# Attention products in one-chunk statements among wide products, the range check inside the programs, the first layer norm by pairs

**Trace summary.** The page is one execution under the profiler, slowest core; times in us unless marked ns, Lnnn a source line. Parts: engine busy times, 40 slices in busy tenths (PEclk is TensorE's granted clock), DMA queues, the critical chain, the costliest instruction groups (busy, mean ns, idle before and its releaser), DMA issues.

```text
span 161.2 us, 4546 instructions; the slowest of 8 cores (154.8 to 161.2 us)
## 1 busy us (share of the span) xinstructions
PE 137.2 (85%) x1951; PEld 85.9 (53%) x1951; DVE 109.6 (68%) x245; ACT 68.5 (42%) x123; POOL 58.2 (36%) x57
## 2 busy tenths in 40 slices
PE   6969499999899987598995996999639999999920
PEld 2333256555365775384673784765434767455710
DVE  6873985949865999994776669914404298896550
ACT  3146248352568825113685223714415126254400
POOL 8500460454442603793310942002006543055200
PEclk9999969999999999869999699699996999999985
DMA  4998820000000000000000000000000000030030
GB/s 112 232 279 230 211 109 4 0 0 0 0 4 0 2 0 4 4 4 0 4 0 10 2 0 4 4 4 0 4 4 4 0 0 0 4 130 0 0 130 10
DMA packets 5047, 6.09 MB, mean 38 GB/s; under 512 B 416, under 2 KB 4256, under 8 KB 5024
## 3 DMA queue, kind: packets, MB, share of 16 engines
q1 hardware_dynamic: 5024, 5.77, 12.5%
HBM read 4.72 MB, written 1.05 MB: 36 GB/s over the span
## 4 chain that ended last, share of the span: by engine, by line
PE 47%; DVE 14%; issue 6%; ACT 3%; DVEq 0%; ACTq 0%
PE ps L1084 27%; PE ps L1160 5%; PE ps L1235 4%; PE ps L1293 4%; DVE kcum L786 2%; DVE xn L712 2%; PE ps L1274 2%; PE ps L1108 2%; DVE xr L751 2%; DVE scores L796 1%; PE ps L1320 1%; DVE elu_m L759 1%; DVE stats L688 1%; PE ps L1310 1%; DVE h L733 1%
## 5 line engine op out<-in xcount | busy, mean ns | idle before, releaser
L354 POOL TENSOR_TENSOR hT<-h,hT 128x512 f16<-128x512 f32 x22 | 25.8, 1178 | 50.8 <-ACT hT L453 50.8
L733 DVE SCALAR_TENSOR_TENSOR h<-ps,silu 128x512 f32<-128x512 f32 x24 | 16.5, 688 | 18.7 <-PE ps L1084 10.6
L1084 PE MATMUL ps<-xT,wg 128*128 128x512 f16 x96 | 26.4, 400 | 1.6 <-ACT xT L438 1.5
L1084 PE MATMUL ps<-xT,wu 128*128 128x512 f16 x96 | 24.7, 380 | 2.6 <-DVE h L733 2.6
L1160 PE MATMUL ps<-wd,hT 128*128 128x256 f16 x192 | 25.3, 285 | 0.0
L453 ACT ACTIVATE hT<-h 128x512 f16<-128x512 f32 x24 | 15.1, 628 | 21.3 <-DVE h L733 21.3
L445 ACT ACTIVATE silu<-ps 128x512 f32<-128x512 f32 x24 | 14.2, 591 | 20.8 <-PE ps L1084 20.8
L1160 PEld LDWEIGHTS ps<-wd,hT 128*128 128x128 f16 x192 | 19.5, 102 | 6.1 <-issue 1.1
L1084 PEld LDWEIGHTS ps<-xT,wg 128*128 128x128 f16 x96 | 9.0, 101 | 12.7 <-ACT silu L445 2.3
L1084 PEld LDWEIGHTS ps<-xT,wu 128*128 128x128 f16 x96 | 8.7, 98 | 12.9 <-DVE h L733 3.2
L1235 PE MATMUL ps<-qz,hT 32*64 32x128 f32 x256 | 12.0, 299 | 2.1 <-DVE scores L796 1.5
(11 more groups left out here) (114 smaller groups left out, 205.6 us busy)
## 6 DMA issues: line engine op xcount, KB each, us to landing
xin<-x SPq DMA_DIRECT2D x4, 256.0 KB, 7.8
out<-xr SPq DMA_DIRECT2D x4, 256.0 KB, 2.3
wd<-w_down SPq DMA_DIRECT2D x1, 768.0 KB, 12.3
wqkv<-w_qkv SPq DMA_DIRECT2D x1, 768.0 KB, 12.1
wg<-w_gate SPq DMA_DIRECT2D x1, 512.0 KB, 7.6
wu<-w_up SPq DMA_DIRECT2D x1, 512.0 KB, 8.7
wg<-w_gate SPq DMA_DIRECT2D x1, 256.0 KB, 5.2
wu<-w_up SPq DMA_DIRECT2D x1, 256.0 KB, 6.5
```

Source lines behind the costliest of these rows:

```text
L354: nc.gpsimd.tensor_tensor(hT16[:, s // KF, s % KF, 1, :], h32[:, n % 2, :], hT16[:, s // KF, s % KF, 0, :], ALU.subtract).then_inc(h_lo_do ...
L733: nc.vector.scalar_tensor_tensor(out=h32[:, n % 2, :] if split else hT[:, s // KF, s % KF, :], in0=ps[:, UP, :], scalar=W_SCALE * (H_UP if ...
L1084: last = nc.tensor.matmul(dst, stationary, moving, start=(i == 0), stop=(i == len(terms) - 1))
```

**Starting point.**

- median time, three runs: 163.05 us (161.66 to 165.37)
- the profiled execution: its time, its span: 163.05 us, 161.2 us
- spans of the 8 cores: 154.8 to 161.2 us, slowest core 1
- mean granted TensorE clock, core 1: 0.932
- PE busy: 137.2 us (85%), 1951 matmuls
- DVE busy: 109.6 us (68%)
- ACT busy: 68.5 us (42%)
- POOL busy: 58.2 us (36%)

**Computes.**

```python
def ffn(x):      # w_gate, w_up: (768, 256), w_down: (256, 768), integers -127..127, scaled by 1/127
    return (silu(x @ wg.T) * (x @ wu.T)) @ wd.T

def attention(x):                       # 16 heads of 16
    q, k, v = split(x @ qkv_w + qkv_b)
    q_prime, k_prime = elu(q) + 1.0, elu(k) + 1.0
    kv_cumsum = cumsum(einsum('bhld,bhle->bhlde', k_prime, v), axis=2)
    context = einsum('bhld,bhlde->bhle', q_prime, kv_cumsum)
    norm = einsum('bhld,bhld->bhl', q_prime, cumsum(k_prime, axis=2))
    return (context / (norm[..., None] + EPS)) @ out_w + out_b

x = x + 0.5 * ffn(layernorm(x))
x = x + attention(layernorm(x))
x = x + 0.5 * ffn(layernorm(x))
```

**Modification.**

- `key_values` and `past` take one chunk of 128 tokens per statement, `values` half a chunk (32 matmuls), `spread` half the chunks; the statements are placed anew among the projections and the gate and up products.
- The range check: the six `largest` reductions, which stood in part between the steps of the last feed-forward and ahead of the last residual, now all stand at the start of the second feed-forward; `count_hits` and `compare_with_limits` follow there. Each engine of the four compute engines loads the flag there too (`decision`) and branches on it at the end. SyncE loads it before its stores.
- The layer norm of the first half makes its statistics, its reciprocal root and its application by pairs of 128-token tiles, and the first gate and up products (step 0) run on 256 columns at a time.
- 17 dummy matmuls stand at the start instead of 26, and the 3 in the first feed-forward go. `masks` and the conversion of the down weights come later on DVE.
- A step's low part has a semaphore of its own where DVE makes it, and a step of `gate_times_up` waits for the low part of two steps before rather than one.

```diff
-WARM = (26, 3, 4, 4, 5, 4)
+WARM = 17
...
+        def decision(eng):
             eng.wait_ge(branch_ready, 1)
-            within_limits = eng.value_load(use_split[0:1, 0:1], min_val=0, max_val=1)
+            return eng.value_load(use_split[0:1, 0:1], min_val=0, max_val=1)
...
 # vector, program
-                ln_stats(xin[:, 0], ln + 1, x_loaded[0])
-                if split:
-                    masks()
-                ln_apply(xin[:, 0], ln + 1)
+                ln_stats(xin[:, 0], ln + 1, 0, x_loaded[0])
+                ln_stats(xin[:, 0], ln + 1, 1, x_loaded[0])
+                ln_apply(xin[:, 0], ln + 1, 0)
+                ln_apply(xin[:, 0], ln + 1, 1)
...
                 gate_times_up(split, b, 0)
+                gate_times_up(split, b, 1)
                 if split:
                     float16_of_down()
-                gate_times_up(split, b, 1)
...
                 q_or_k(b, 0, 0)
-                if split:
-                    largest(0, wg[:, :, :].bitcast(I32))
                 q_or_k(b, 0, 1)
...
                 lo_of_xt(split, 0, ln + 5, 1)
+                    largest(0, wg[:, :, :].bitcast(I32))
+                mask(b, 6)
+                    largest(1, wu[:, :, :].bitcast(I32))
+                    largest(2, wd[:, :, :].bitcast(I32))
                 gate_times_up(split, b, 12)
-                mask(b, 6)
+                    largest(3, wqkv[:, :, :])
                 mask(b, 7)
                 gate_times_up(split, b, 13)
+                    largest(NL - 1, bv[:, :])
+                    largest(4, wo[:, :, :]).then_inc(limits_ready, 1)
+                    hits_of_limits()
                 normalise(split, b, 4)
...
                 gate_times_up(split, b, 14)
+                    compare_with_limits()
+                    choice.append(decision(dve))
...
 # tensor, program, first half of the attention
-                past(b, 0)
-                score(b, 2, 0)
-                project_qk(split, b, 1, 0)
-                score(b, 2, 1)
-                project_qk(split, b, 1, 1)
-                denominators(split, b, 0)
-                score(b, 3, 0)
-                values(b, 0)
-                score(b, 3, 1)
-                project_qk(split, b, 1, 2)
-                project_qk(split, b, 1, 3)
-                spread(split, b, 0)
-                values(b, 1)
-                values(b, 2)
-                values(b, 3)
-                score(b, 4, 0)
+                key_values(b, 0, 1)
+                key_values(b, 0, 2)
+                key_values(b, 0, 3)
+                score(b, 2, 0)
+                project_qk(split, b, 1, 0)
+                project_qk(split, b, 1, 1)
+                score(b, 2, 1)
+                past(b, 0, 0)
+                past(b, 0, 1)
+                past(b, 0, 2)
+                past(b, 0, 3)
+                score(b, 3, 0)
+                denominators(split, b, 0)
+                values(b, 0, 0)
+                values(b, 0, 1)
+                values(b, 1, 0)
+                values(b, 1, 1)
+                project_qk(split, b, 1, 2)
+                project_qk(split, b, 1, 3)
+                score(b, 3, 1)
+                spread(split, b, 0, 0)
+                spread(split, b, 0, 1)
+                values(b, 2, 0)
+                values(b, 2, 1)
+                values(b, 3, 0)
+                score(b, 4, 0)
+                values(b, 3, 1)
...
 # tensor, program, end of the second half of the attention
-                gate_up(split, b, 14, (0,))
-                score(b, 7, 1)
-                values(b, 4)
-                values(b, 5)
-                values(b, 6)
-                values(b, 7)
-                gate_up(split, b, 14, (1,))
-                gate_up(split, b, 15, (0,))
-                down(split, b, 12)
-                output(split, b, 1, 0)
+                gate_up(split, b, 12, 0)
+                values(b, 4, 0)
+                values(b, 4, 1)
+                values(b, 5, 0)
+                values(b, 5, 1)
+                score(b, 7, 0)
+                gate_up(split, b, 12, 1)
+                gate_up(split, b, 13, 0)
+                score(b, 7, 1)
+                gate_up(split, b, 13, 1)
+                gate_up(split, b, 14, 0)
+                values(b, 6, 0)
+                values(b, 6, 1)
+                values(b, 7, 0)
+                values(b, 7, 1)
+                gate_up(split, b, 15, 0)
+                gate_up(split, b, 14, 1)
+                    count_hits()
+                output(split, b, 1, 0)
+                output(split, b, 1, 1)
+                gate_up(split, b, 15, 1)
+                gate_up(split, b, 16, 0)
+                    choice.append(decision(pe))
+                gate_up(split, b, 16, 1)
```

More of the change, by code:

```diff
@@ L248, in build, with tiles, ln_count, wait_lo @@
         block = ctx.enter_context(nc.Block())
-        def again_unless_within(eng, program):
+        def tiles(i):
+            return slice(0, T) if i is None else slice(2 * i, 2 * i + 2)
+        def ln_count(at, i=None):
+            b, stage = divmod(at - 1, N_LN)
+            return b * (N_LN + 1) + (stage + 2 if i is None else i + 1)
+        def wait_lo(eng, b, n):
+            if n in LO_ON_VECTOR:
+                eng.wait_ge(h_lo_dve_done, LO_ON_VECTOR.index(n) + 1)
+            else:
+                eng.wait_ge(h_lo_done, 2 + n + 1 - sum(k < n for k in LO_ON_VECTOR))
+        def decision(eng):
             eng.wait_ge(branch_ready, 1)
-            within_limits = eng.value_load(use_split[0:1, 0:1], min_val=0, max_val=1)
+            return eng.value_load(use_split[0:1, 0:1], min_val=0, max_val=1)
+        def again_unless(within_limits, eng, program):
             with eng.If(within_limits == 0):
@@ L414, in _ @@
             program(True, 0)
-            again_unless_within(pool, program)
+            again_unless(choice[0], pool, program)
         @block.scalar
         def _(act):
+            choice = []
             def float16_of(j, i):
@@ L674, in lo_of_attention_weight, with ln_stats @@
                                                op0=ALU.mult, op1=ALU.subtract).then_inc(split_ready, 1)
-            def ln_stats(src, at, loads=()):
+            def ln_stats(src, at, i=None, loads=()):
+                part = tiles(i)
+                count = ln_count(at, i)
                 b, stage = divmod(at - 1, N_LN)
@@ L683, in ln_stats @@
                     dve.wait_ge(res2_done, b * 4 + 2 * (stage - 3))
-                for t in range(T):
+                for t in range(part.start, part.stop):
                     if loads and t % 2 == 0:
@@ L698, in ln_stats @@
[L698 to L704, removed]
@@ L706, in ln_apply @@
-            def ln_apply(src, at):
-                dve.wait_ge(rstd_ready, at)
+                dve.wait_ge(stats_done, count)
+                mean_e, dev_e, mean_o, dev_o = (stats[:, part, k] for k in (1, 2, 4, 5))
+                nc.vector.tensor_tensor(mean2[:, part], mean_e, mean_o, ALU.add)
+                nc.vector.tensor_tensor(gap[:, part], mean_e, mean_o, ALU.subtract)
+                nc.vector.scalar_tensor_tensor(out=dev[:, part], in0=dev_e, scalar=E * LN_EPS, in1=dev_o,
+                                               op0=ALU.add, op1=ALU.add).then_inc(sums_done, 1)
@@ L708, in ln_apply @@
+            def ln_apply(src, at, i):
+                dve.wait_ge(rstd_ready, ln_count(at, i if at % N_LN == 1 else None))
                 if at > 1:
-                    dve.wait_ge(xt_done, 2 * (at - 1))
-                for t in range(T):
+                    dve.wait_ge(xt_done, 2 * (at - 2) + i + 1)
+                for t in (2 * i, 2 * i + 1):
                     last = nc.vector.tensor_scalar(xn[:, t, :], src[:, t, :], mean[:, t:t + 1],
                                                    rstd[:, t:t + 1], ALU.subtract, ALU.mult)
-                    if t % 2:
-                        last.then_inc(xn_ready, 1)
+                last.then_inc(xn_ready, 1)
@@ L765, in q_or_k @@
                 dve.wait_ge(elu_done, b * N_PROJ + (4 * h + j + 1))
+                if h == 0 and j == 0:
+                    dve.wait_ge(index_steps, 8)
                 nc.vector.tensor_tensor(dst, elu_e[:, j % 2, :], elu_r[:, j % 2, :], ALU.add).then_inc(kq_done, 1)
@@ L1246, in key_values @@
                     pe.wait_ge(res2_done, b * 4 + 2)
-                for c in range(T):
-                    for f in range(KE):
+                for f in range(KE):
+                    for g in range(4):
+                        rows = slice(GROUP * g, GROUP * g + GROUP)
+                        col = f * P + GROUP * g
+                        at = (c * KE + f) * GROUP
+                        for a in range(2):
+                            keys = slice(a * SUB, a * SUB + SUB)
+                            last = nc.tensor.matmul(ps[rows, NUM + a, at:at + GROUP],
+                                                    k_tok[keys, c, col:col + GROUP], v_pair(keys, T * h + c, f, g),
```

(81 more changed lines are left out.)

407 lines of the change are left out of this document (200 added, 207 removed).

**Estimate beforehand.** The prediction took TensorE, 85% busy, to bound the kernel, with its idle time and the work after it removable. Terms: 4.5 + 2.5 + 1.7 + 2.5 - 2 = 9.2 us, so 163.05 - 9.2 = 153.9 us, range 149.5 to 158.5.

**Outcome.** Faster: a run takes 9.0% less time than it did.

The kernel after the change takes 148.08 us (median of 12 runs, 147.07 to 150.20); the kernel before, in 13 runs timed beside it, 165.0 us (161.66 to 169.63). The ratio is 0.910, interval 0.906 to 0.914: 9.0% faster.

The account below looks back on a forecast made before the run.

Parts of the forecast that it names:

- Gaps inside the runs of small matmuls: TensorE idle in `values` (6.0 us) and `denominators` (1.6 us) from late instructions; wide products between recover 4.5 of 7.6 us.
- The start: TensorE's waits for `gate_times_up` (2.6 us) and first transposed input (1.5 us); pairs and later conversion recover 2.5 of 4.1.
- VectorE's full stretch: VectorE, nearly full between 50 and 72 us, leads the chain of waits; moving wg's reduction out saves 1.7 us.
- The end: 5.4 us from flag write to span end; with the flag long known, the jump runs beside last stores, saving 2.5.
- 2 us lost: Second half: reductions among masks and normalisations, and TensorE's wait for the flag ahead of step 16's up product, cost 2 us.
- The strongest way to the other side: Gaps follow the small-matmul count regardless; four large reductions (7.0 us) plus flag hold TensorE, giving everything back: 164 us.

**Why the prediction was right in its direction and too small in its sum.**

Forecast were 153.9 us, range 149.5 to 158.5, faster. Measured: 148.1 us, ratio 0.910 (0.906 to 0.914). The kernel is faster as forecast; the gain was put at 9.2 us and is 15 to 17, and 148.1 us lies 1.4 under the range's low end.

**The main cause of the outcome** is the new joint order of all engines in the attention, above all in its second half. Given to the old kernel (with two small moves that alone are worth a ratio of 0.985), it brought the ratio to 0.937: 7.9 us of about 165. In that half TensorE's idle time fell by 5.0 us, and the same products took 2.5 us less because its clock no longer fell. Neither part of the order does it alone, as far as it was tried. When in the old kernel only the `values` statements, 64 small products each, were set apart on TensorE, the ratio was 1.004. When in the changed kernel only the `values` statements went back into long runs, it took about 5 us more. The reading of this is that wide products between the small ones let instructions arrive in time, and that score, mask and step 13 of the feed-forward have to come early as well, so that nothing is waited for where the gap was. Which moved statement carries how much is open.

Point by point:

- *Gaps inside the runs of small matmuls, 7.6 us, read as late instructions; 4.5 counted as gain.* The reading was right: 640 small matmuls on zeros, with nothing to wait for, came in bursts of 128, one every 3.5 to 4 us, and TensorE resumed 2.3 to 2.5 us after each 16 KB packet of instructions. In the changed kernel 1.1 us of these gaps are left, 6.5 us less. The step that failed is that the gain of the attention's new order is the length of the gaps that it closes. It is not: set apart on TensorE alone, the gaps fell by 4.7 us, the waits for other engines rose by 4.3, and the time stayed. With the other engines' order it was 7.9 us in one half. This term, 4.5 less the 2 us lost to the check, left 2.5 us for the attention behind its first stretch, and by the timeline it gained 7.2. Even with all 7.6 us of gaps counted the sum would have given 150.8.
- *The clock* was no term of the sum, and no reason was given for leaving it out. After the gaps TensorE worked at half clock for some 3 us each time (0.50 granted from 122.5 to 125.5 us in the kernel before); the change leaves it nearly always full, and nearly the same products are 4.6 us shorter over the whole kernel. The Trainium skill, TensorE: Matmul & The Clock Gate, "Part 1: The HAM clock gate", ties the clock to how busy TensorE has been; the trace agrees, it fell after idle time in the runs of small matmuls.
- *The start, 2.5 us* from pairs in the first layer norm and the later conversion of the down weights: 2.1 us by the timeline. The size was right, but it was not tried by itself, and the later `masks` go with a new gap of 1.1 us in it.
- *VectorE's full stretch, 1.7 us* for the reduction of wg: 3.3 us there. The term missed that GpSimd's two bias additions leave the place beside VectorE's `xn` and scan. These took 3.40 and 2.72 us before, 2.33 and 1.21 in the old kernel with reduction and additions moved, and 1.37 and 1.22 in the changed kernel. Both moves together were worth a ratio of 0.985, 2.5 us.
- *The end, 2.5 us*, since the flag is known early: 6.2 us became 3.7. The size was right. With check and flag put back the changed kernel took 151.8 us, and 2.7 us of it lay at the end.
- *2 us lost* to the reductions among the masks and to the wait for the flag: not there. With the check put back the time rose by 3 to 4 us and not by 2.2, and the stretch that the check had left was no shorter (76.8 us against 76.5). VectorE had the room: in the kernel before it stood still for 3.2 us ahead of the last mask and for 4.6 us ahead of the normalisation in the second half of the attention, where the reductions now lie.
- *The strongest way to the other side*, gaps that go by the number of small matmuls whatever stands between them, would have shown with 13 wide products behind every 128 small ones: there was no gap for 14 us, and then one of 1.5 us.

**What to carry to other kernels.**

Count instructions, not only busy time. Here a block of 256 came every 3.5 to 4 us in a run of small matmuls, so a run of 192 small matmuls with their weight loads left TensorE idle for 2.0 us and one of 256 for 4.0, and the clock fell behind both. Spreading such runs with wide products did not pay here while it pushed back what the other engines wait for. Move the statements of all engines together, and look in the trace at what stands where the gap was. A check that decides at the end of a program can be made where an engine has room; here neither the check nor the flag's way to the engines then cost anything that can be seen, and the end got 2.5 us shorter.

**What the runs showed of the hardware that was not expected.**

- The pace of the blocks: 3.46 us three times and 4.02 us once for 128 small matmuls, although the 16 KB themselves pass within 0.25 us. From the packet to TensorE's next instruction it was 2.3 to 2.5 us, four times in the kernel before and four times in the run of 640 on zeros.
- VectorE's instructions stretch beside GpSimd's: a scan of 128x512 took 2.72 us beside the bias addition and 1.21 without. Of four `xn` tiles beside the first addition (63.96 to 66.30) only the first was long: 2.43 us, to 0.16 us behind the addition's end, then 0.40 each. It was not always VectorE that gave way: a scan of 1.21 us and an `xT` of 0.66 beside the second addition kept their times, and that addition took 3.20 us instead of 2.34. The Trainium skill, GPSIMD Engine Reference, "Key points", says that GpSimd shares its SBUF interfaces with VectorE; the traces agree.
- Loading a flag in the midst of the program takes little or no visible time on TensorE. The load itself lasts 0.49 us, from 112.5, while the attention's output product runs; the gate product before and the up product behind it in the program start at 114.03 and 115.04 us, 1.0 us apart, where other such pairs are 0.9 to 1.0 apart.
